# Doubled context rows, idle products on TensorE and a smaller fill in an eight-core transformer kernel

**Trace summary.** How to read it: one execution, slowest core, us unless ns; L and a number is a source line. 1 busy time by engine, 2 the same in 40 slices (tenths; PEclk the granted TensorE clock), 3 DMA queues, 4 the chain that set the end, 5 groups by cost and what they waited for, 6 DMA issues and landing times. The chain is left out here.

```text
span 730.2 us, 11254 instructions; the slowest of 8 cores (712.4 to 730.2 us)
## 1 busy us (share of the span) xinstructions
PE 571.3 (78%) x4531; PEld 281.5 (39%) x4531; DVE 354.2 (49%) x634; ACT 276.8 (38%) x453; POOL 89.8 (12%) x172
## 2 busy tenths in 40 slices
PE   3398789884897698999999999976485157788865
PEld 1266322221565323335545555445153124222222
DVE  7345779813436322212444455023375626798434
ACT  2132157782233212322444444223122121467851
POOL 1410000002244300000000000010410320000002
PEclk9999579996768655555999999556567565599985
DMA  4470000001601000000000000000501330000000
GB/s 103 51 132 2 1 1 1 2 1 52 163 8 23 0 1 0 1 0 1 2 1 2 2 1 2 1 0 1 111 1 47 68 79 22 0 2 1 2 1 7
DMA packets 21297, 16.41 MB, mean 22 GB/s; under 512 B 7662, under 2 KB 18062, under 8 KB 21246
## 3 DMA queue, kind: packets, MB, share of 16 engines
q1 hardware_dynamic: 21150, 15.50, 10.3%
q0 software_dynamic: 96, 0.20, 0.1%
HBM read 9.86 MB, written 0.13 MB: 14 GB/s over the span
## 5 line engine op out<-in xcount | busy, mean ns | idle before, releaser
L1522 DVE TENSOR_REDUCE mx<-ps 128x2 f32<-128x802 f32 (+1 forms) x158 | 123.9, 829 | 26.2 <-PE ps L1433 25.3
L1830 DVE TENSOR_REDUCE mx<-ps 128x2 f32<-128x802 f32 x64 | 62.6, 992 | 128.8 <-PE ps L1688 128.8
L1490 ACT ACTIVATE probs<-ps 128x1024 f32<-128x1024 f32 (+1 forms) x104 | 101.7, 1035 | 23.0 <-PE ps L1421 22.6
L1816 ACT ACTIVATE probs<-ps 128x512 f32<-128x512 f32 (+1 forms) x112 | 57.3, 563 | 82.0 <-PE ps L1750 82.0
L1735 PE MATMUL ps<-qf,kf 32*128 32x256 f32 (+1 forms) x416 | 72.8, 472 | 5.3 <-ACT probs L1816 4.7
L1433 PE MATMUL ps<-kt,qs 64*128 64x401 bf16 x256 | 61.8, 403 | 18.2 <-DVE mx L1522 16.8
L1688 PE MATMUL ps<-kf,qf 32*128 32x401 f32 x256 | 71.2, 659 | 0.0
L1449 PE MATMUL ps<-probs,v 128*9 128x256 f32 (+1 forms) x832 | 67.8, 397 | 0.5 <-ACT probs L1490 0.5
L1735 PEld LDWEIGHTS ps<-qf,kf 32*128 32x128 f32 (+1 forms) x416 | 41.1, 215 | 42.1 <-ACT probs L1816 23.4
L1421 PE MATMUL ps<-qs,kt 64*128 64x256 bf16 (+1 forms) x416 | 47.2, 287 | 11.3 <-ACT qs L1482 7.9
L1433 PEld LDWEIGHTS ps<-kt,qs 64*128 64x128 bf16 x256 | 15.4, 97 | 71.7 <-DVE mx L1522 59.4
(11 more groups left out here) (372 smaller groups left out, 783.7 us busy)
## 6 DMA issues: line engine op xcount, KB each, us to landing
kt<-k SPq DMA_DIRECT2D x12, 400.2 KB, 6.2
li<-in_L_xattn_a_li_w SPq DMA_DIRECT2D x5, 256.0 KB, 4.0
ctx_s<-in_ctx_t SPq DMA_DIRECT2D x2, 400.2 KB, 5.0
qs<-q_pieces SPq DMA_DIRECT2D x9, 64.0 KB, 6.6
wq<-in_l_wq SPq DMA_DIRECT2D x2, 256.0 KB, 4.5
w<-in_l_w_t SPq DMA_DIRECT2D x2, 256.0 KB, 6.3
li<-in_l_li_twice SPq DMA_DIRECT2D x1, 512.0 KB, 6.5
w<-in_L_ffn_w SPq DMA_DIRECT2D x1, 512.0 KB
```

The source lines that it names most:

```text
L1490: act.activation(pr[0:m, u % 3, :], pair[0:m].rearrange("p a n -> p (a n)"), ACT.Exp, scale=scale).then_inc(s_free, 1)
L1522: dve.tensor_reduce(mx[:, n % 2, i0:i0 + count], src, AX_X, ALU.max).then_inc(freed(step), 1)
L1816: act.activation(pr[0:m, s % RINGS, i, 0:wide], bank(of)[0:m, 0:wide], ACT.Exp, scale=scale).then_inc(bank_free, 1)
L1830: dve.tensor_reduce(mx[:, p % 2, i, :], two(of)[:, :, 0:CH], AX_X, ALU.max).then_inc(pair_free, 1)
```

**Timings so far.**

| what | value |
|---|---|
| time, median of 2 runs | 730.78 us (723.55 to 738.01) |
| time of the profiled execution | 732.02 us |
| span of its slowest core (core 2), and of the others | 730.2 us, 712.4 to 720.7 us |
| mean granted TensorE clock, core 2 and all cores | 0.763, 0.763 to 0.787 |
| TensorE busy | 571.3 us, 78% |
| VectorE, ScalarE, GpSimd busy | 354.2, 276.8, 89.8 us |

**Reference program.**

```python
def _layernorm(x, axis=-1, eps=1e-05):
    m = jnp.mean(x, axis=axis, keepdims=True)
    v = jnp.var(x, axis=axis, keepdims=True)
    return (x - m) / jnp.sqrt(v + eps)
...
            xn = _ln(x, lnx_g, lnx_b)
            yn = _ln(y, lny_g, lny_b)
            q = jnp.einsum('bsc,hcd->bhsd', xn, wq)
            k = jnp.einsum('btc,hcd->bhtd', yn, wk)
            v = jnp.einsum('btc,hcd->bhtd', yn, wv)
            a = jax.nn.softmax(jnp.einsum('bhsd,bhtd->bhst', q, k) * D ** (-0.5), axis=-1)
...
            o = jnp.einsum('bhst,bhtd->bhsd', a, v)
            o = o.transpose(0, 2, 1, 3).reshape(x.shape[0], x.shape[1], H * D)
            x_out = x + o @ li1_w + li1_b
            h = jax.nn.gelu(_ln(x_out, ln3_g, ln3_b) @ li2_w + li2_b, approximate=False)
            return x_out + h @ li3_w + li3_b
...
    x = x + _L0_xattn_ref(_layernorm(x, axis=-1), ctx_512, ...)
    x = x + _L0_ffn_ref(_layernorm(x, axis=-1), ...)
    x = x + _L1_xattn_ref(_layernorm(x, axis=-1), ctx_512, ...)
    x = x + _L1_ffn_ref(_layernorm(x, axis=-1), ...)
    x = x + _L2_xattn_ref(_layernorm(x, axis=-1), ctx_512, ...)
    x = x + _L2_ffn_ref(_layernorm(x, axis=-1), ...)
    x = x + _L3_xattn_ref(_layernorm(x, axis=-1), ctx_512, ...)
    x = x + _L3_ffn_ref(_layernorm(x, axis=-1), ...)
```

**Modification.** Three things change. The normalized context of layer 1 is written twice, to partitions 0 to 63 and 64 to 127, with the key and value weights doubled alike; products of even tiles use the lower half of the rows and those of odd ones the upper half, and they stand in twos, all value products and the keys of pairs 2 and 3 now ahead of pair 0. In the last pair, products whose result nothing reads stand beside the scores, and at the beginnings and ends of small stages stand bfloat16 products of a tile of zeros (`stay_busy`), which nothing reads either. The ones of `kt0` come by two DMAs from a tile of an eighth of its size.

```diff
--- before.py
+++ after.py
@@ -52,6 +52,7 @@
         self.identb = sb("identb", [P, P], BF16)
         self.ones = sb("ones_row", [1, P])
         self.mhalf = sb("mhalf", [P, NT])
+        self.steady = sb("steady", [P, BANK], BF16)
         self.stats = sb("bn_stats_t", [P, NT, 6])
         self.mv = sb("mean_var", [P, NT, 2])
         self.ve = sb("var_eps", [P, NT])
@@ -89,6 +90,7 @@
         def _(pool):
             pool.memset(k.ident[:], 0.0).then_inc(zeroed, 1)
             pool.memset(k.ones[:], 1.0)
+            pool.memset(k.steady[:], 0.0).then_inc(zeroed, 1)
             pool.memset(k.mhalf[:], -0.5)
             pool.wait_ge(zeroed, 1)
             pool.affine_select(out=k.ident[:], in_=k.ident[:], compare_op=ALU.not_equal, fill=1.0,
@@ -101,6 +103,12 @@
 NC = 1
 NCH = NT // NC
 CW = NC * P
+
+
+def stay_busy(pe, k, bank, count):
+
+    for _ in range(count):
+        pe.matmul(k.ps[:, bank, :], k.identb[:], k.steady[:], start=True, stop=True)
 
 
 def chunk_tiles(c):
@@ -211,11 +219,14 @@
             def _(pe):
                 if project:
                     keys.project(pe, k)
+                else:
+                    stay_busy(pe, k, 3, 6)
                 for c in range(NCH):
                     pe.wait_ge(normed, NC * c + NC)
                     for j in range(NC):
                         ins = pe.transpose(k.ps[:, c, P * j:P * j + P], xn[:, NC * c + j, :], k.ident[:])
                     ins.then_inc(turned, 1)
+                stay_busy(pe, k, 3, 3)
 
             @block.scalar
             def _(act):
@@ -272,6 +283,8 @@
                 if i >= 2:
                     pe.wait_ge(taken, i - 1)
                 if kind == "n":
+                    if c == 0:
+                        stay_busy(pe, k, 7, 4)
                     pe.wait_ge(normed, NC * c + NC)
                 for j in range(NC):
                     ins = pe.transpose(k.ps[:, i % 2, P * j:P * j + P], src[:, NC * c + j, :], k.ident[:])
@@ -283,6 +296,7 @@
                     at = C * (t % NC)
                     ins = pe.matmul(bank[:, at:at + C], xt[:, P * t:P * t + P], w, start=True, stop=True)
                 ins.then_inc(summed, 1)
+            stay_busy(pe, k, 7, 5)
 
         @block.scalar
         def _(act):
@@ -353,11 +367,13 @@
         def _(pe):
             if context is not None:
                 context.turn(pe, k)
+            stay_busy(pe, k, 3, 4 if context is not None else 9)
             for c in range(NCH):
                 pe.wait_ge(normed, NC * c + NC)
                 for j in range(NC):
                     ins = pe.transpose(k.ps[:, c, P * j:P * j + P], xn[:, NC * c + j, :], k.ident[:])
                 ins.then_inc(turned, 1)
+            stay_busy(pe, k, 3, 4)
 
         @block.scalar
         def _(act):
@@ -446,6 +462,7 @@
 
         @block.tensor
         def _(pe):
+            stay_busy(pe, k, 7, 6)
             for kind, c in plan:
                 if kind == "turn":
                     pe.wait_ge(normed, NC * c + NC)
@@ -478,6 +495,7 @@
                             ins = pe.matmul(bank[:, C * (t % NC):C * (t % NC) + C], big[:, j, P * t:P * t + P], w3[:, j, :],
                                             start=(j == 0), stop=(j == 3))
                     ins.then_inc(summed, 1)
+            stay_busy(pe, k, 2, 4)
 
         @block.scalar
         def _(act):
@@ -946,6 +964,7 @@
             for t in range(QT):
                 ins = pe.matmul(cbank[:, t:t + 1], q[:, P * t:P * t + P], wk[:, CC:R], start=True, stop=True)
             ins.then_inc(fold_full, 1)
+            stay_busy(pe, k, 0, 8)
 
             pe.wait_ge(parts, 3)
             pe.wait_ge(fold_in, 4)
@@ -1076,10 +1095,15 @@
         self.qp = [q_pieces[:, i, :] for i in range(3)]
 
         self.qs = sb("qs", [P, GH, TOK], BF16)
+        self.ones = sb("ones_rows", [P, LC], BF16)
 
     def key_sends(self):
 
         return [(self.kt0[FREE + p::STEP, :, :], self.kp[KPIECE[p]][:]) for p in sorted(range(PIECES), key=lambda p: KPIECE[p])]
+
+    def free_sends(self):
+
+        return [(self.kt0[f::STEP, :, :], self.ones[:]) for f in range(FREE)]
 
     def query_sends(self):
 
@@ -1108,7 +1132,7 @@
         pool.wait_ge(self.ones_set, 1)
 
     def set_pads(self, dve):
-        dve.memset(self.tiles.kt0[:], 1.0)
+        dve.memset(self.tiles.ones[:], 1.0)
         dve.memset(self.tiles.qs[:], 0.0)
 
     def project(self, pe, k):
@@ -1139,7 +1163,7 @@
 
     def send_first(self, sp):
 
-        for dst, src in self.tiles.key_sends()[0:KPIECE.count(0)]:
+        for dst, src in self.tiles.free_sends() + self.tiles.key_sends()[0:KPIECE.count(0)]:
             sp.dma_start(dst, src).then_inc(self.sent, 16)
 
     def send_rest(self, sp):
@@ -1147,7 +1171,7 @@
             sp.dma_start(dst, src).then_inc(self.sent, 16)
 
     def wait_sent(self, sp):
-        sp.wait_ge(self.sent, 16 * PIECES)
+        sp.wait_ge(self.sent, 16 * STEP)
 
 
 def first_queries(nc, k, keys, tiles, xt, wcq, bcq, y, w, at, b, loads):
@@ -1587,20 +1611,15 @@
         for i, T in enumerate((0, 0, 1, 2, 3, 3, 4, 5)):
             maxes[p, T].append(("max", p + 1, i))
     extra = {key: [] for key in maxes}
-    for T in range(4):
-        extra[0, T] += [("vproj", t) for t in (2 * T + 6, 2 * T + 7) if t < KT]
-    extra[0, 3] += [("kproj", 1, 0)]
-    extra[0, 4] += [("kproj", 1, 1), ("kproj", 1, 2)]
-    extra[0, 5] += [("kproj", 1, 3)]
     extra[1, 1] += [("qproj", 1)]
     for n in (2, 3):
-        for c in range(4):
-            extra[2 * n - 2, c] += [("kproj", n, c)]
+        for T in (2, 4):
+            extra[2 * n - 2, T] += [("kproj", n, T - 2), ("kproj", n, T - 1)]
+    ahead = [("vproj", t) for t in range(KT - 1)] + [("kproj", 1, c) for c in range(4)] + [("vproj", KT - 1)]
     plan = [("bank", "qproj", 0)] + [("bank", "kproj", 0, c) for c in range(4)]
     for i in range(8):
         plan.append(("pair", "max", 0, i))
-        if i < 6:
-            plan.append(("bank", "vproj", i))
+        plan += [("bank",) + e for e in ahead[2 * i:2 * i + 2 + (i == 7)]]
     plan += [("cut", 0), ("bank", "neg", 0)]
     for p in range(PAIRS):
         for T in range(KSTEPS):
@@ -1699,12 +1718,13 @@
                             ins = pe.matmul(bank(of)[:, S * i:S * i + S], wq[:, P * a:P * a + P], xt[:, 0:S], start=True,
                                             stop=True)
                     elif kind == "kproj":
-                        n, lo = of[1], CH * of[2]
-                        ins = pe.matmul(bank(of)[:, 0:CH], wk[:, P * n:P * n + P], ct[:, lo:lo + CH], start=True, stop=True)
+                        n, lo, half = of[1], CH * of[2], slice(CC * (of[2] % 2), CC * (of[2] % 2) + CC)
+                        ins = pe.matmul(bank(of)[:, 0:CH], wk[half, P * n:P * n + P], ct[half, lo:lo + CH], start=True,
+                                        stop=True)
                     elif kind == "vproj":
                         t = of[1]
-                        m = rows_in(t)
-                        ins = pe.matmul(bank(of)[0:m, :], ct[:, P * t:P * t + m], wv, start=True, stop=True)
+                        m, half = rows_in(t), slice(CC * (t % 2), CC * (t % 2) + CC)
+                        ins = pe.matmul(bank(of)[0:m, :], ct[half, P * t:P * t + m], wv[half, :], start=True, stop=True)
                     else:
                         p = of[1]
                         pe.wait_ge(cut, 2 * p + 2)
@@ -1734,6 +1754,12 @@
                         for i in range(2):
                             pe.matmul(o[i][0:m, S * at:S * at + S], kf[rows(p, i), n, P * t:P * t + m], qf[rows(p, i), n, :],
                                       start=(at == 0), stop=False)
+                        if p == PAIRS - 1 and at == 0:
+                            if T == 0:
+                                wait_pair_reuse(pe, ("turn", p))
+                            for j in range(2):
+                                pe.matmul(two(("turn", p))[:, j, 0:CH], qf[rows(p - 1, j), n, 0:P], kf[rows(p - 1, j), n, 0:CH],
+                                          start=True, stop=True)
                         if at < len(items):
                             of = items[at]
                             if of[2] == 0 and of[1] % 2 == 0:
@@ -2255,14 +2281,16 @@
         pe.wait_ge(self.normed, 1)
         for q in range(4):
             for n, t in enumerate(GROUPS[q]):
-                ins = pe.transpose(k.ps[0:CC, 4 + q, P * n:P * n + P], self.c[:, t, :], k.ident[:])
+                for half in (0, CC):
+                    ins = pe.matmul(k.ps[half:half + CC, 4 + q, P * n:P * n + P], self.c[:, t, :], k.ident[:], start=True,
+                                    stop=True)
             ins.then_inc(self.turned, 1)
 
     def affine(self, act, k):
         for q in range(4):
             lo, hi = BANK * q, min(BANK * q + BANK, LC)
             act.wait_ge(self.turned, q + 1)
-            act.activation(self.ct[:, lo:hi], k.ps[0:CC, 4 + q, 0:hi - lo], ACT.Identity, scale=self.g_col,
```

(13 more changed lines are left out.)

**Predicted.** TensorE was taken to bound the wide cross attention of layer 1, partly at half clock; 731 - 25 - 11 - 8 = 687 us, put at 680 since doubled products may raise the clock earlier; range 658 to 703.

**Outcome.** The kernel now needs 8.5% less time.

The changed kernel takes 665.06 us (median) against 728.81 us; the ratio is 0.9147, with a 95% interval of 0.9113 to 0.918. That is 64 us less where 51 were forecast, inside the stated range. In this and the other runs a median is over all executions, and a ratio leaves out the slow ones (over 1.5% above the fastest of their kernel, or with the four cores of one die over 1% behind the other four at a lower clock).

A forecast was written before the change was run, and what follows sets the result against it.

The forecast's parts named there:

- The first term: Wide attention through pair 1: value and key products side by side save about 17 us, an earlier clock rise another 8.
- a reason to go from 687 to 680: Doubled products may raise the clock already ahead of pair 0, so 680 us was put as likeliest instead of 687.
- That the products of zeros cost what they return: Small stages: about a hundred idle products, 0.64 us for two at half clock, counted even with a higher clock's return.
- The second term: Last pair of the wide attention: idle products on free row groups make it like a middle pair, 11 us less.
- The third term: Two VectorE fills of 10.73 us shrink to an eighth: about 4 us each, 8 together.
- TensorE's own work then ends those stages: In the stages of the two shrunken fills, TensorE's work sets the end, so about 4 us saved each.
- The strongest way to slower: Clock does not follow, halves run one after the other, idle products cost 32 us against 8 saved: 755 us; slower 0.02.

**Why the prediction was right, and where its sum was off.**

The kernel went from 728.81 to 665.06 us; 680 had been forecast, with 658 to 703 as the range.

**Main cause.** Most of the 64 us is the granted clock of TensorE in the wide cross attention of layer 1, together with the pairing of products there. Its stretch ahead of the first pair of heads took 34.5 us at 0.50 before and 19.7 at 1.00 after, pair 0 went from 38.5 to 16.6 us and the last pair from 33.7 to 20.7 (core 0 of each); in all the wide attention went from 224.8 to 173.3 us on core 0 and from 238.9 to 174.9 between the slowest cores. Taking parts away from the changed kernel shows what carries it. The columns on the clock are of the profiled execution: on how many of its eight cores the clock was at 0.50 at the first query product or fell within 2 us behind it, and on how many of these it was back at 1.00 ahead of pair 0. The last column counts the cores of all executions with a span over 675 us.

| products of zeros (`stay_busy`) | key and value products | time | ahead of pair 0, profiled execution | clock low at the start | back ahead of pair 0 | cores over 675 us |
|---|---|---|---|---|---|---|
| all | on both halves of the rows | 665.06 us | 19.7 us, all cores | 0 | - | 2 of 96 |
| eight, right ahead of the stage | on both halves | 667.05 us | 19.7 to 21.3 us | 2 | 2 | 0 of 32 |
| none | on both halves | 684.19 us | 35 us on 3 of 8 cores, 21 to 22 on 5 | 8 | 5 | 14 of 48 |
| all | on one half | 693.87 us | 26.3 us on 7 of 8 cores, 50.6 on one | 1 | 0 | 7 of 40 |
| none | on one half | 701.74 us | 49.5 to 50.6 us, all cores | 8 | 0 | 31 of 32 |

So the two do different things. The products of zeros keep the clock from falling as the stage begins; with the products on both halves of the rows a clock that has fallen mostly comes back within a few us, and on one half in none of these cases. With both, the 36.7 us from the last line to the first are saved on every core of the profiled execution. With one of them, some cores get it and others do not, and since the slowest of eight sets the time, half of it or more is lost. Whether it is the rows in use, or that the products run side by side, that brings the clock back was not separated.

**The first term (25 us forecast) was mis-sized: 52 us on the slowest core, 38 on core 0.** It said that the key and value products would run side by side, at half clock, and save 17 us, and that the clock would then rise sooner and save 8. Side by side was right, and near in size: two value products take 2.08 us at half clock, where 2.2 had been put, and 1.13 at full clock instead of 1.98 on one half. Ahead of pair 0 the halves gave 15 us where the clock was at 0.50 (49.9 to 35.0), and 6.6 where it was at 1.00. The step that failed was to price the work ahead of pair 0 at half clock: it ran at 1.00 from its first product. From its start to the end of pair 1 the wide attention went from 109.1 to 57.1 us between the slowest cores and from 93.9 to 55.5 on core 0. The forecast had left this case as a reason to go from 687 to 680, far less than it was worth, and had put it down to the doubled products; without the products of zeros these brought the clock back in time on five cores of eight.

**That the products of zeros cost what they return was the other step that failed.** Without any of them the kernel took 684.19 us, so they are worth 17 to 19 us. They do not get it in the small stages: without them the cores that soon had their clock back ended at 655 to 662 us, with them the cores end at 656 to 663. They pay by the clock that they bring into the next, long stage. Eight of the 92 do that (667.05 us). Their price was misread as well: 0.64 us for two was read from two products on different rows of the array, which overlap; four products of zeros took 1.04 us at a clock of 1.00 and 1.91 at 0.50, so 0.48 each at half clock and not 0.32.

**The second term was right in mechanism and in size: 11 forecast, 11 to 13 measured.** Without the idle products of the last pair it took 31.7 to 34.2 us instead of 20.7 to 22.2, at a clock of 0.55 to 0.62, and the kernel took 678.08 us.

**The third term was near in size (8 forecast, 7 to 11 measured), but its two halves were not alike.** With the fill of the whole key tile put back the kernel took 676.38 us. The step "TensorE's own work then ends those stages" was right for the second fill, where VectorE now waits 6.04 us for TensorE, but the gain there is 7.1 us, not 4: the next stage's key products, which stand ahead of its norm's, begin 5.6 us earlier and take 4.14 us instead of 5.68. For the first fill the traces leave at most some 3 us, less than the spread of the cores.

Between the slowest cores of the two profiled executions the parts add up: 52.0 us to the end of pair 1 and 12.0 in the last pair, 6.4 behind the wide attention, less 3.4 by which it began later, make 67.0 of the 67.1 us between 730.2 and 663.1. Some of that is the draw of the cores: 15 of the 52 us were lost on that one core before, whose clock rose later than on the others, and between the medians of the eight cores the gain is 58 us. So the total came nearer to the forecast than its first term, and it stayed within the range because that was 45 us wide and the other terms were near. The strongest way to slower did not come: the products ran side by side and the clock followed.

**What to carry to other kernels.**

Read the granted clock by stretch and by core before pricing a stage in TensorE's time; where it is at half while the engine is busy, look at which rows of the array its products use and at what the engine did just before. A few idle products in the wait right ahead of a long stage can be worth more (15 to 17 us for eight here) than running its products side by side at full clock (6.6 us), while the other 84 of them, elsewhere, returned nothing that shows. In a program of eight cores judge such a change by the slowest core: a measure that keeps the clock on most cores gives only part of its worth until it keeps it on all.

**What the runs showed of the hardware that was not expected.**

A busy TensorE need not get its full clock. With neither the products of zeros nor the second half of the rows, one core was busy 49.90 of 49.90 us ahead of pair 0 at a granted clock of 0.51 (1.2 GHz nearly throughout); in pair 0, whose products stand on all four row groups, the clock rose within 20 us. The rows alone do not decide it: with the products on both halves, but without those of zeros, a core was busy 42.85 of 44.30 us at 0.50. The Trainium skill, "TensorE: Matmul & The Clock Gate", What's actually happening, says that activity releases the throttle; the stretch of 49.90 us without a pause does not agree with that as it stands, the rise in pair 0 does.

Products of zeros count for the clock. Without them it fell on all eight cores as the wide attention began, with eight of them it was low there on two, with all 92 on none, and the eight took the kernel from 684.19 to 667.05 us.

The clock of a stretch is not the same on all cores: in one execution of the kernel without products of zeros the same 78 products took 21.0 us on core 6 and 35.0 on core 2, which run the same program on different batch items. The clock had fallen on both. On the three cores where it stayed low it fell 1.2 to 1.3 us after the first query product, on the five where it came back between 1.9 us before and 0.6 us after. That is one execution, and what decides it was not found.
